# Layers 1 and 2 of a three-layer channel network by seven block products, images in pairs, weights streamed

## The diff under test

Layers 1 and 2 are computed as 2 x 2 blocks (two halves of the channels in, two halves out, and the two tiles of positions) with seven block products of sums of blocks; layer 3 keeps eight plain ones. Images go in pairs: six jobs for a pair (layer 1 of a, of b, layer 2 of a, of b, layer 3 of a, of b), of seven steps each in the first four and eight in the last two; a step is 27 products. Weight blocks and their sums, split into high and low, lie in memory and are streamed through five places on chip, one load of 1.18 MB for a fast step or for two plain ones. Those of layer 1 are made before and during job 0, those of layer 2 during jobs 0 and 1 and those of layer 3 during job 2. The normalisation's factors go to all partitions by way of memory instead of TensorE. Operands of a step (a block of 128 x 1536, high and low) have three places. The diff, cut to its core:

```diff
-LAYERS = 3
-NPH = LAYERS * TILES
-THIRDS = 3
...
+PAIRS = B // 2
+JOBS = 6 * PAIRS
+FAST, PLAIN = 7, 8
+ORDER = ["W11", "W12", "S2", "S3", "S1", "W22", "S4"]
+FRESH = {FAST: (1, 2, 4), PLAIN: (1, 2, 5, 6)}
+W_SLOTS = 5
+OPS = 3
...
-        w_hi = sb("w_hi", [P, LAYERS, T, T, P], F32R)
-        w_lo = sb("w_lo", [P, LAYERS, T, T, P], F32R)
-        bc = psum("bc", [P, TOK])
...
+    w_dram = nc.dram_tensor("w_dram", (2, FAST, P, 2, HALF, HC), F32, kind="Internal").ap()
+    w3_dram = nc.dram_tensor("w3_dram", (4, P, 2, HALF, HC), F32, kind="Internal").ap()
+        wr = sb("wr", [P, W_SLOTS, 2, HALF, HC], F32R)
+        a_hi = sb("a_hi", [P, OPS, HALF, TOK], F32R)
+        a_lo = sb("a_lo", [P, OPS, HALF, TOK], F32R)
+        bc = sb("bc", [P, TILES, TOK])
...
+        def operand(n, j):
+            i, o = source(n), target(n)
+            if not fast(n):
+                return block(i, j)
+            return [block(i, 0), block(i, 1), block(o, 2), block(i, 2), block(i, 0), block(i, 1), block(i, 3)][j]
...
+            def load_chunk(i):
+                q, j = divmod(i, 32)
+                sp.wait_ge(p_done, chunk_end(i - W_SLOTS))
+                if i < FAST + W_SLOTS:
+                    sp.wait_ge(w1_stored[i % W_SLOTS], 16 * ((i - W_SLOTS) // W_SLOTS + 1))
+                if j < 28:
+                    layer, c = j // 14, j % 7
+                    if q == 0 and layer == 0:
+                        sp.wait_ge(w1_stored[c % W_SLOTS], 16 * (c // W_SLOTS + 1))
+                    if q == 0 and layer == 1:
+                        wait_pieces(sp, N_W2 - 1)
+                    src = w_dram[layer, c]
+                else:
+                    if q == 0:
+                        wait_pieces(sp, N_W2 + N_W3 - 1)
+                    src = w3_dram[j - 28]
+                sp.dma_start(wr[:, i % W_SLOTS].bitcast(F32), src).then_inc(w_loaded[i % W_SLOTS], 16)
...
+            def store_piece(n):
+                sp.wait_ge(piece_ready, n + 1)
+                if n < N_W2:
+                    dst = w_dram[1, ORDER.index(W2_PIECES[n % FAST]), :, :, n // FAST, :]
+                else:
+                    tc, half = divmod(n - N_W2, 2)
+                    dst = w3_dram[2 * (tc // HALF) + half, :, :, tc % HALF, :]
+                sp.dma_start(dst, stage(n)).then_inc(piece_stored[n % 2], 16)
...
+            def spread_rstd(n, tile):
+                count = fasts(n)
+                sp.wait_ge(rstd_ready, 2 * count + tile + 1)
+                sp.dma_start(r_dram[tile].rearrange("(p b) -> p b", p=P), lnr[:, tile, :]).then_inc(r_stored[tile], 16)
+                sp.wait_ge(r_stored[tile], 16 * (count + 1))
+                wait(sp, norm_ready, 4 * count)
+                if role(n) == 0 and n > 0:
+                    sp.wait_ge(z_ready, 6 * image_of(n))
+                sp.dma_start(bc[:, tile, :], r_dram[tile].partition_broadcast(P)).then_inc(bc_loaded[tile], 16)
...
+            def bank_free(n, k, o):
+                if fast(n):
+                    if k == 3:
+                        pe.wait_ge(e_ready, 12 * fasts(n) + o + 1)
+                    elif k == 4:
+                        pe.wait_ge(add_ready, 3 * fasts(n) + 1)
+                    elif k in (5, 6):
+                        pe.wait_ge(e_ready, 12 * fasts(n) + 3 * (k - 4) + o + 1)
+                    elif k == 7:
+                        pe.wait_ge(add_ready, 3 * fasts(n) + 2)
+                elif k in (5, 6):
+                    pe.wait_ge(x1_ready, 12 * plains(n) + 3 * (k - 5) + o + 1)
+                if k <= 2 and n == 0:
+                    pe.wait_ge(wsum_ready, T)
+                elif k == 1:
+                    if fast(n - 1):
+                        pe.wait_ge(add_ready, 3 * fasts(n - 1) + 3)
+                    else:
+                        pe.wait_ge(x1_ready, 12 * plains(n - 1) + 6 + o + 1)
+                elif k == 2:
+                    if fast(n - 1):
+                        pe.wait_ge(e_ready, 12 * fasts(n - 1) + 9 + o + 1)
+                    else:
+                        pe.wait_ge(x1_ready, 12 * plains(n - 1) + 9 + o + 1)
...
+            def step(n, k):
+                m, i = op_at(n, k), chunk_at(n, k)
+                w, a, g = wr[:, i % W_SLOTS], m % OPS, banks(n, k)
+                for when, key in small_at(n):
+                    if when == k:
+                        do_small(n, key)
+                turns(n, k, 0)
+                if i < FAST:
+                    pe.wait_ge(w1_ready, i + 1)
+                else:
+                    pe.wait_ge(w_loaded[i % W_SLOTS], 16 * loads_of_slot(i))
+                pe.wait_ge(op_ready, m + 1)
+                fresh = k in FRESH[steps(n)]
+                for c in range(HALF):
+                    if c == 1:
+                        turns(n, k, 1)
+                    for o in range(HALF):
+                        if c == 0:
+                            bank_free(n, k, o)
+                        acc = products[:, HALF * g + o, :]
+                        hi, lo = w[:, 0, c, o * P:(o + 1) * P], w[:, 1, c, o * P:(o + 1) * P]
+                        nc.tensor.matmul(acc, hi, a_hi[:, a, c, :], start=(fresh and c == 0), stop=False,
+                                         skip_group_check=True)
+                        nc.tensor.matmul(acc, lo, a_hi[:, a, c, :], start=False, stop=False, skip_group_check=True)
+                        mm = nc.tensor.matmul(acc, hi, a_lo[:, a, c, :], start=False, stop=(c == HALF - 1),
+                                              skip_group_check=True)
+                        if c == HALF - 1:
+                            mm.then_inc(p_done, 1)
...
+            def copy_out(n, which):
+                layer = role(n) // 2
+                i, k = [(0, 1), (1, 3), (3, 4), (2, 7)][which]
+                dst = block(target(n), i)
+                if n == 2 and which == 0:
+                    act.wait_ge(s2_made, 12)
+                if n in (2, 3) and which == 2:
+                    wait_pieces(act, N_W2 - 1 if n == 2 else N_W2 + N_W3 - 1)
+                if role(n) == 2 and n > 2 and which == 0:
+                    act.wait_ge(stored, 64 * (2 * (n // 6)))
+                for o in range(HALF):
+                    act.wait_ge(p_done, done(n, k) - 2 + o)
+                    c = HALF * (i % 2) + o
+                    nc.scalar.activation(dst[:, o, :], products[:, HALF * banks(n, k) + o, :], ACT.Identity,
+                                         bias=bias[layer][:, c:c + 1], scale=1.0).then_inc(e_ready, 1)
...
+            def square(n, no):
+                i = (0, 3, 1, 2)[no]
+                wait(act, sq_used, 4 * fasts(n) + no)
+                if no == 0 and role(n) == 0 and n > 0:
+                    act.wait_ge(z_ready, 6 * (image_of(n) - 1))
+                if no < 3:
+                    act.wait_ge(add_ready, 3 * fasts(n) + no + 1)
+                else:
+                    act.wait_ge(e_ready, 12 * fasts(n) + 12)
+                nc.scalar.activation(sq[:], block(target(n), i), ACT.Square).then_inc(sq_ready, 1)
...
+            def high(n, j):
+                m = first_op(n) + j
+                if fast(n) and 2 <= j <= 5:
+                    act.wait_ge(t_made, 4 * fasts(n) + (2, 3, 1, 4)[j - 2])
+                else:
+                    wait_input(act, n, 3 if fast(n) and j == 6 else j)
+                if m >= OPS:
+                    act.wait_ge(p_done, op_end(m - OPS))
+                nc.scalar.activation(a_hi[:, m % OPS], operand(n, j), ACT.Copy).then_inc(hi_ready, 1)
...
+            def high_piece(no):
+                if no >= 2:
+                    act.wait_ge(piece_stored[no % 2], 16 * (no // 2))
+                dst = stage(no)[:, 0, :].bitcast(F32R)
+                if no < N_W2:
+                    c, j = divmod(no, FAST)
+                    if j < 3:
+                        act.wait_ge(cent2_ready, 2 * c + 2)
+                    else:
+                        act.wait_ge(s2_made, 4 * c + j - 2)
+                    nc.scalar.activation(dst, w2_part[W2_PIECES[j]], ACT.Copy).then_inc(phi_ready, 1)
+                else:
+                    act.wait_ge(half_ready, 12 + no - N_W2 + 1)
+                    nc.scalar.activation(dst, turn[:, 0:HC], ACT.Copy).then_inc(phi_ready, 1)
...
-                mm = nc.tensor.matmul(bc[:], ones_r[:], diag[:, part, :, :].rearrange("p a b -> p (a b)"),
-                                      start=(part == 0), stop=(part == 1))
...
+            def low(n, j):
+                m = first_op(n) + j
+                dve.wait_ge(hi_ready, m + 1)
+                nc.vector.tensor_tensor(a_lo[:, m % OPS], operand(n, j), a_hi[:, m % OPS].bitcast(F32), ALU.subtract) \
+                    .then_inc(op_ready, 1)
...
+            def t_sum(n, which):
+                i, o = source(n), target(n)
+                b11, b21, b12, b22 = (block(i, x) for x in range(4))
+                t2 = block(o, 2)
+                if which == 1:
+                    wait_input(dve, n, 2)
```

(266 more changed lines are left out.)

1115 lines of the change are left out of this document (581 added, 534 removed).

## The program it belongs to

```python
# layer 0 (conv_preact), per position; _gn normalises 32 groups of channels
h = transpose(_gn(x), (0, 2, 3, 1))
h = gelu(_layernorm(h @ W1.T + b1, g1, beta1), approximate=False)
h = gelu(_layernorm(h @ W2.T + b2, g2, beta2), approximate=False)
x = x + transpose(h @ W3.T + b3, (0, 3, 1, 2))
# layer 1 (conv_preact): a gate per image and channel
v = _gn(x)
s = v.mean(axis=(2, 3)) @ W.T + b
x = x + v * clip(s / 6 + 0.5, 0, 1)[:, :, None, None]
```

## The kernel as it stood

| | |
|---|---|
| median of 3 runs | 2544.49 us (2544.07 to 2546.32) |
| profiled execution | 2545.14 us, span 2543.4 us |
| mean granted TensorE clock | 0.986 |
| TensorE (PE) busy | 2485.3 us, 98% |
| VectorE (DVE) busy | 1610.8 us, 63% |
| ScalarE (ACT) busy | 870.6 us, 34% |
| GpSimd (POOL) busy | 628.6 us, 25% |
| chain of waits, share on TensorE | 95% |
| DMA | 254.33 MB, mean 100 GB/s |

### Its profile

The page is one execution under the profiler, slowest core; times in us unless marked ns, Lnnn a source line. Parts: engine busy times, 40 slices in busy tenths (PEclk is TensorE's granted clock), DMA queues, the critical chain, the costliest instruction groups (busy, mean ns, idle before and its releaser), DMA issues.

```text
span 2543.4 us, 28008 instructions
## 1 busy us (share of the span) xinstructions
PE 2485.3 (98%) x11248; PEld 2065.5 (81%) x11248; DVE 1610.8 (63%) x2116; ACT 870.6 (34%) x1260; POOL 628.6 (25%) x428
## 2 busy tenths in 40 slices
PE   5999999999999999999999999999999999999995
PEld 4888888888888888888888888888888888888884
DVE  5465756666575666766757575666766757576655
ACT  4332424333232342424324243332423324243330
POOL 0322313223031331313213031231313213032230
PEclk6999999999999999999999999999999999999998
DMA  7112422424133232422414123241422324123122
GB/s 263 51 34 77 141 67 76 138 74 144 60 111 107 74 134 83 142 72 69 145 65 153 55 93 120 77 141 61 135 101 69 133 77 141 67 89 125 44 100 93
DMA packets 109665, 254.33 MB, mean 100 GB/s; under 512 B 9440, under 2 KB 9440, under 8 KB 109024
## 3 DMA queue, kind: packets, MB, share of 16 engines
q1 hardware_dynamic: 109536, 252.54, 29.6%
HBM read 202.14 MB, written 50.38 MB: 99 GB/s over the span
## 4 chain that ended last, share of the span: by engine, by line
PE 95%; issue 2%; DVE 1%; DMA 1%; ACT 1%; POOL 0%; DVEq 0%; POOLq 0%; ACTq 0%
PE products L413 31%; PE products L415 30%; PE products L414 30%; PE small L361 2%; PE bc L371 1%; DVE w_lo L585 0%; ACT w_hi L450 0%; DMA x_sb<-in_L_conv_W 0%; PE small L334 0%; DMA xs<-in_x 0%; DVE t_ring L652 0%; PE products L345 0%; DMA m_all<-m_dram 0%; DVE x_sb L673 0%; DVE xstat L601 0%
## 5 line engine op out<-in xcount | busy, mean ns | idle before, releaser
L413 PE MATMUL products<-a_hi,w_hi 128*128 128x512 f32 x3456 | 1358.4, 393 | 5.5 <-DVE a_lo L714 5.5
L414 PE MATMUL products<-a_hi,w_lo 128*128 128x512 f32 x3456 | 1346.1, 389 | 0.0
L415 PE MATMUL products<-a_lo,w_hi 128*128 128x512 f32 x3456 | 1346.0, 389 | 0.0
L544 POOL TENSOR_TENSOR sqsum<-sqsum,sq 128x512 f32<-128x512 f32 x320 | 543.2, 1697 | 1211.8 <-ACT sq L484 1184.2
L413 PEld LDWEIGHTS products<-a_hi,w_hi 128*128 128x128 f32 x3456 | 649.5, 188 | 137.0 <-issue 5.8
L415 PEld LDWEIGHTS products<-a_lo,w_hi 128*128 128x128 f32 x3456 | 649.1, 188 | 137.4
L414 PEld LDWEIGHTS products<-a_hi,w_lo 128*128 128x128 f32 x3456 | 649.8, 188 | 131.3
L471 ACT ACTIVATE t_ring<-products,vec 128x512 f32<-128x512 f32 x384 | 267.1, 696 | 776.1 <-PE products L415 776.1
L490 ACT ACTIVATE t_ring<-t_ring,vec 128x512 f32<-128x512 f32 x384 | 278.4, 804 | 428.9 <-DVE t_ring L700 428.9
L712 DVE CAST a_hi<-t_ring 128x1536 fp32r<-128x1536 f32 x192 | 234.2, 1220 | 299.9 <-PE products L415 263.7
L714 DVE TENSOR_TENSOR a_lo<-t_ring,a_hi 128x1536 fp32r<-128x1536 f32 x192 | 395.0, 2057 | 20.7 <-DVE a_hi L712 0.9
(11 more groups left out here) (59 smaller groups left out, 533.4 us busy)
## 6 DMA issues: line engine op xcount, KB each, us to landing
xs<-in_x SPq DMA_DIRECT2D x96, 512.0 KB, 5.5
t_ring<-in_x SPq DMA_DIRECT2D x64, 768.0 KB, 4.6
x_sb<-in_x SPq DMA_DIRECT2D x32, 1536.0 KB, 9.5
out<-x_sb SPq DMA_DIRECT2D x60, 768.0 KB, 5.1
lw<-in_L_conv_W SPq DMA_DIRECT2D x90, 384.0 KB, 3.7
m_all<-m_dram SPq DMA_DIRECT2D x16, 384.0 KB, 3.9
x_sb<-in_L_conv_W SPq DMA_DIRECT2D x2, 2304.0 KB, 8.7
t_ring<-in_L_conv_W SPq DMA_DIRECT2D x2, 2304.0 KB, 9.3
```

What stands on the lines that cost most here:

```text
L413: nc.tensor.matmul(acc, w_hi[:, layer, c, o, :], a_hi[:, c, :], start=(c == 0), stop=False)
L414: nc.tensor.matmul(acc, w_lo[:, layer, c, o, :], a_hi[:, c, :], start=False, stop=False)
L415: mm = nc.tensor.matmul(acc, w_hi[:, layer, c, o, :], a_lo[:, c, :], start=False, stop=(c == T - 1))
L544: nc.gpsimd.tensor_tensor(sqsum[:], sqsum[:], sq[:, n % 2, :], ALU.add).then_inc(sq_used, 1)
```

## On the chip

New time over old: 1.0824, so slower.

The kernel became slower: 2752.7 us (median of 4 runs, 2751.62 to 2761.58) against 2544.72; the ratio is 1.0824, 95% interval 1.0801 to 1.0847. The profiled execution took 2761.58 us.

A forecast was written before the change was run, and what follows sets the result against it. TensorE was taken to bound the kernel: products 2155 us, sums 83, setup 45 and tail 24 made 2307 us without waits. With 45 us of waits it predicted 2350 us, between 2300 and 2440.

The forecast's parts named there:

- The saving on the products and broadcasts: On TensorE, seven block products of eight in layers 1 and 2 save 196 us; broadcasts moved to memory save 29 us.
- 36 us were forecast for a job of layer 1 or 2: VectorE's low halves, normalisations, operand sums and additions take some 36 us in a fast job lasting 42.8 us.
- job 0, for which over 43 us were forecast: In job 0 of a pair, VectorE also adds the gate and the last residual, and passes 43 us.
- The tail: The end of the kernel keeps its 24 us.
- I put the waits at 45 us in all: TensorE's waits over the whole kernel, including VectorE, weight making and weight streaming, total 45 us.
- 83 us for sums: The sums on TensorE stay as in the kernel before, about 83 us.
- The waits for making the weights: Making layer 2's weights during jobs 0 and 1 holds ScalarE up once, perhaps 20 us.
- The setup: Before the products, the setup treats one weight matrix instead of three and takes 45 us.
- its strongest way to a slower kernel: Streamed weights and the statistics' round trip make each of 352 steps wait about 0.9 us, giving about 2660 us; slower 0.09.

## Looking back

### Why the prediction was wrong

**The main cause.** TensorE waits for a path that the change made long: GpSimd's adding up of the squares, sums over the channels on TensorE, their read by VectorE, GpSimd's power, a store to memory and a load back, VectorE's normalisation. With the sums on TensorE and the round trip through memory left out, and the work of the other engines kept, the kernel took 2456.0 us in place of 2752.7, 297 us less and 3.5% faster than before (some 24 us of it lie ahead of the first product, because the setup's group sums went too). With the sums alone left out it took 2632.9, and VectorE then waited 133 us for the factors; leaving out the round trip as well was worth another 177 us. The second cause is the making of the weights of layers 2 and 3 among the first products: with those left out the kernel took 2650.8 us, 102 us less.

**What was right.** The saving on the products and broadcasts, 196 and 29 us, is what the trace shows: undisturbed steps still run at 0.2267 us a product. VectorE's work was sized well or too high: 36 us were forecast for a job of layer 1 or 2, and jobs 1 to 3 of the fourth pair have 42, 35 and 30 us; job 0, for which over 43 us were forecast, has 33, and a whole pair of images 214. The tail stayed as forecast.

**The step that failed** is "I put the waits at 45 us in all". Beyond the products the forecast had 83 us for sums and 45 for waits; between the first product and the last the trace has 517. (The 83 us were what was left over in the kernel before. They are 60 us at the sums, 17 us of products off their pace and 6 us behind the last product.) The reason given for the short waits was that 36 us of VectorE's work fit into a job of 42.8 us. It does fit, and VectorE is busy for only 214 of the 324 us of a pair. But it works in a fixed order. A read of 0.15 us stood behind the low half of an operand, which waited for ScalarE, and TensorE's next sum waited for that read; moving the reads ahead alone gave 94 us. With the sums left out, an addition that frees a bank stood behind a normalisation that waited for factors from memory, and products waited 116 us for such additions. A busy share says nothing of such a chain; it has to be followed from the end of one step to the latest moment at which the next needs it. The sum of an engine's own waits says little either: VectorE's longest, for ScalarE's high halves, was 553 us in all, and it was still 489 us in the run without sums and round trip, which was faster than before.

**Further terms.** Most waits are paid for again: the products right after them run at half clock, 1.2 GHz. Not all are; after a wait of 2.43 us at 750 us the granted clock was 1.00. Products more than 0.3 us apart without a wait took 121 us beyond their pace, 13 before. The forecast had no such term. The waits for making the weights were put at 20 us, for those of layer 2 alone, and making those of layers 2 and 3 cost 102. The setup was put at 45 us and took 59: TensorE stood 28.9 us for the first image's statistics just before its first product.

**The weight stream** was, together with the statistics' round trip, what the forecast called its strongest way to a slower kernel: about 0.9 us of wait at every step. With its loads cut to 64 bytes a partition from the second pair on, the kernel took 2720.3 us, so that traffic costs 32 us. The other half was the right one, though not as a wait at every step: the round trip through memory was long. A store of 2 KB took 12.6 us where it was issued behind large loads in the same queue of issues.

**What stays open.** The round trip was left out only together with the sums, so its own share in the full kernel is not known; the store alone has 5% of the full kernel's chain of waits. Leaving it out also freed the queue of issues, which stood 298 us in all until these stores had landed, so delay by traffic and delay by that queue's order are not told apart. What stands ahead of the slowest stores are two loads of residuals and one of weights. With the weight loads cut to 64 bytes the store took 10.3 us in place of 12.6, which points at the residuals. No run left out the round trip alone, and none issued the store ahead of the loads.

### What to carry to other kernels

Work saved on the busiest engine is worth only what the chain of small dependent steps leaves: when a change shortens the products and at the same time lengthens the way from one step's result to the next step's operand, count that way step by step, in the fixed order of each queue, with the DMA landing times. Small reads that release another engine belong ahead of large work in a queue; moving them gave 94 us here. Small transfers that stand in a dependency chain would by the same reasoning go ahead of bulk loads, but no run here tried it. A gain that reappears as a longer wait (faster sums, same time) says that the engine made faster does not set the pace.

### What the runs showed of the hardware

- TensorE's granted clock fell to 0.50 with a wait of 1.37 us ahead of sums that are themselves 2.0 us of small matmuls, and 13 products then started in 5.6 us, where at 1.00 a whole step of 27 had started in 6.1. Sums of 1.8 us without a wait, one step earlier, left it at 1.00.
- A weight load of 128 x 128 float32 took 329 ns with columns 16 bytes apart and 192 ns with neighbouring ones. The Trainium skill's page "SBUF — State Buffer", under "Door 1: The DMA port swizzle", speaks of 16-byte lines in which each access to a new line pays a penalty; the two numbers agree with it. At a granted clock of 0.50 the load of neighbouring columns took 333 ns and that of columns 16 bytes apart 330, so there the spacing cost nothing.
- A store of 2 KB landed after 2.6 us when issued ahead of two loads of 1.57 MB and after 12.5 us when issued behind them and a weight block of 1.18 MB. The Trainium skill's page "DMA: Bandwidth & Descriptors", under "Queues, rings and completion order", says that descriptors are consumed in ring order on each engine; that agrees.
